# Mixture-of-experts passes split by choice: the first scatters partial rows, the second gathers them and finishes the output

### What is the reference?

```python
# q, k, v = projections of x @ Wp.T + bp; D = 1024, 16 heads
# each token attends to tokens i-1, i, i+1 of its sequence
x = _layernorm(x + attention(x) @ Wo.T + bo)
router_probs = sigmoid(x @ router_w.T)                 # E = 8 experts
top_w, sel = top_k(router_probs, 2)
top_w = top_w / (top_w.sum(-1) + 1e-20)
h = einsum('td,edw->etw', x, W1e)                      # W = 1024
y = einsum('etw,ewd->etd', square(relu(h)), W2e)
out = layernorm(x + sum over the two chosen experts of top_w * y)
```

### What does the change do?

The tokens' first choices and second choices get slots, tables and passes of their own: 39 passes (`NP = NT + E - 1`) each, 78 in all. A lane does 13 passes of first choices, then 13 of second choices in reverse order of the experts. A pass of first choices gathers its gates with its rows, VectorE computes `row + g1*y` from PSUM and GpSimd scatters 1,028 fp32 values per token (the row and g2) to `accd` by token. A pass of second choices gathers these rows, VectorE adds `g2*y` and computes the statistics, ScalarE normalises, and GpSimd scatters the output rows by token. Slots without a token carry an index beyond the bound in the scatters. The table and the indices of the second choices are computed on VectorE during passes 3 and 5. `yslot`, its stores, the step after the passes and the copies of y by ScalarE are gone; the x rows have 6 buffers instead of 4.

```diff
-LANE = 24
-NS = NL * LANE
+NP = NT + E - 1
+NS = 2 * NP
+LANE = NP // NL
+AW = 1028
...
+    def a_scatter(g, s):
+        g.wait_ge(o_ev, 2 * use_o["y", s] + 2)
+        g.indirect_dma_start(out=accd[:, :], out_offset=rows_of(xs_u, s),
+                             in_=ab[:, (s % AB) * AW:(s % AB + 1) * AW], in_offset=None,
+                             bounds_check=bnd_t, oob_is_err=False).then_inc(sc_a[s % AB], 16)
+
+    def a_gather(g, s):
+        n = s - NP
+        if n == 0:
+            for i in range(AB):
+                g.wait_ge(sc_a[i], 16 * ((NP + AB - 1 - i) // AB))
+        if n >= AG:
+            g.wait_ge(o_ev, 2 * use_o["y", s - AG] + 2)
+        g.indirect_dma_start(out=ag[:, (n % AG) * AW:(n % AG + 1) * AW], out_offset=None, in_=accd[:, :],
+                             in_offset=rows_of(xi_u, s), bounds_check=bnd_t,
+                             oob_is_err=True).then_inc(ld_ag[n % AG], 16)
...
         for s in range(NS):
-            lane, i = order[s]
-            if i + 1 < LANE:
-                w_gather(g, lane, i + 1, False)
-            if s >= 1:
-                lane, i = order[s - 1]
-                if i + 1 < LANE:
-                    w_gather(g, lane, i + 1, True)
+            if s in lane_next:
+                if order[lane_next[s]][1] >= NP:
+                    g.wait_ge(d_wi, 2)
+                g.wait_ge(j_mm, GA + 2 * s + 2)
+                w_gather(g, lane_next[s], False)
+            if s >= 1 and s - 1 in lane_next:
+                g.wait_ge(o_mm, 2 * use_o["y", s - 1] + 2)
+                w_gather(g, lane_next[s - 1], True)
             if s + 3 < NS:
                 x_gather(g, s + 3)
-        for i in range(3):
-            g.wait_ge(y_st[i], 16 * (NS // 3))
-        g.wait_ge(d_yi, 1)
-        for j in range(NT):
-            y_gather(g, j)
+            if 1 <= s <= NP:
+                a_scatter(g, s - 1)
+            if s >= NP:
+                a_gather(g, s)
+            if s >= NP + 2:
+                o_scatter(g, s - 2)
+        o_scatter(g, NS - 2)
+        o_scatter(g, NS - 1)
...
+    def dve_first_half(v, s):
+        a = ab[:, (s % AB) * AW:(s % AB + 1) * AW]
+        g = gt[:, (s % XG) * 2:(s % XG) * 2 + 2]
+        v.wait_ge(ld_gt[s % XG], 16 * (s // XG + 1))
+        if s >= AB:
+            v.wait_ge(sc_a[s % AB], 16 * (s // AB))
+        v.tensor_copy(a[:, 1024:1025], g[:, 1:2])
+        v.wait_ge(o_mm, 2 * use_o["y", s] + 2)
+        v.scalar_tensor_tensor(a[:, 0:1024], po, g[:, 0:1], c1024(xg, s % XG), ALU.mult, ALU.add).then_inc(o_ev, 2)
+
+    def dve_second_half(v, s):
+        n = s - NP
+        a = ag[:, (n % AG) * AW:(n % AG + 1) * AW]
+        r = c1024(r2, n % 2)
+        v.wait_ge(ld_ag[n % AG], 16 * (n // AG + 1))
+        if n >= 2:
+            v.wait_ge(n_o, n - 1)
+        v.wait_ge(o_mm, 2 * use_o["y", s] + 2)
+        v.scalar_tensor_tensor(r, po, a[:, 1024:1025], a[:, 0:1024], ALU.mult, ALU.add).then_inc(o_ev, 2)
+        v.drain()
+        dve_stats(v, r, bst2[:, (n % 2) * 12:(n % 2) * 12 + 12],
+                  mv2[:, (n % 2) * 8:(n % 2) * 8 + 8]).then_inc(n_ln, 1)
...
         for s in range(NS):
             if s + 1 < NS:
                 dve_sq(v, s + 1)
             if s + 2 < NS:
                 dve_xg(v, s + 2)
-            if s == 4:
-                dve_yslots(v)
...
+            if s == 3:
+                dve_table(v, 1)
+            if s == 5:
+                dve_index(v, 1)
+            if s < NP:
+                dve_first_half(v, s)
+            else:
+                dve_second_half(v, s)
```

More of the change, by code:

```diff
@@ L35, in tile_order @@
 def tile_order():
+    turns = [0, 0, 0, 1] + [2, 1, 0] * NP
     left = [LANE] * NL
-    order = []
-    for lane in [0, 0, 0, 1] + [2, 1, 0] * NS:
+    order, before = [], [None] * NL
+    for lane in turns:
         if left[lane]:
-            order.append((lane, LANE - left[lane]))
+            t = lane * LANE + LANE - left[lane]
             left[lane] -= 1
+            order.append((lane, t, before[lane]))
+            before[lane] = t
+    for i in range(LANE):
+        for lane in (2, 1, 0):
+            t = NP + lane * LANE + LANE - 1 - i
+            order.append((lane, t, before[lane]))
+            before[lane] = t
     return order
@@ L203, in build_program @@
     rv = sb("rv", [128, 12], F32)
[L204 to L217, removed]
+    pick = sb("pick", [128, 2 * NP], BF16)
+    at = sb("at", [128, 3 * NP], F32)
+    bt = sb("bt", [128, NP], F32)
+    same = sb("same", [128, NP], F32)
+    xg = sb("xg", [128, XG * 1024], BF16)
+    xgT = sb("xgT", [128, 2 * 1024], BF16)
+    hr = sb("hr", [128, 4 * 512], BF16)
+    a_sb = sb("a_sb", [128, 2 * 1024], BF16)
+    aT = sb("aT", [128, 2 * 1024], BF16)
+    gt = sb("gt", [128, XG * 2], F32)
+    ab = sb("ab", [128, AB * AW], F32)
+    ag = sb("ag", [128, AG * AW], F32)
     r2 = sb("r2", [128, 2 * 1024], F32)
-    ot = sb("ot", [128, 4 * 1024], F32)
+    ot = sb("ot", [128, OT * 1024], F32)
     bst2 = sb("bst2", [128, 2 * 12], F32)
@@ L236, in build_program @@
     b_z = sem("b_z")
[L237 to L240, removed]
+    j_mm = sem("j_mm")
+    j_ev = sem("j_ev")
+    ta_tr = sem("ta_tr")
+    ta_ev = sem("ta_ev")
+    tb_tr = sem("tb_tr")
+    tb_ev = sem("tb_ev")
+    o_mm = sem("o_mm")
+    o_ev = sem("o_ev")
     d_qk = sem("d_qk")
@@ L267, in build_program @@
     d_wi = sem("d_wi")
-    d_yi = sem("d_yi")
-    ld_xg = sems("ld_xg", 4)
+    d_gt = sem("d_gt")
+    st_gt = sem("st_gt")
+    ld_xg = sems("ld_xg", XG)
+    ld_gt = sems("ld_gt", XG)
     ld_w1 = sems("ld_w1", NL)
     ld_w2 = sems("ld_w2", NL)
[L272 to L275, removed]
     h_sq = sem("h_sq")
[L277 to L284, removed]
+    sc_a = sems("sc_a", AB)
+    ld_ag = sems("ld_ag", AG)
     n_ln = sem("n_ln")
     n_o = sem("n_o")
-    st_o = sems("st_o", 2)
-    bnd_x, bnd_w, bnd_y = (st.enter_context(nc.gpsimd.register(n)) for n in ("bnd_x", "bnd_w", "bnd_y"))
-    NA = NT + 2
+    sc_o = sems("sc_o", OT)
+    bnd_w = st.enter_context(nc.gpsimd.register("bnd_w"))
+    bnd_t = st.enter_context(nc.gpsimd.register("bnd_t"))
     PROJ = (ck, cv, cq)
@@ L298, in build_program @@
     gfirst = [0]
-    for a in range(NA):
+    for a in range(ATT):
         gfirst.append(gfirst[-1] + len(groups(a)))
     GA = gfirst[-1]
-    order = tile_order()
-    pos_in = {order[s]: s for s in range(NS)}
-    def tile_of(s):
-        return order[s][0] * LANE + order[s][1]
+    use_ta, use_tb, use_o = {("x", 0): 0}, {}, {}
+    for a in range(NT + 4):
+        if a + 1 < ATT:
+            use_ta["x", a + 1] = len(use_ta)
+        if a >= 4:
+            use_ta["r", a - 4] = len(use_ta)
+    for j in range(NT):
+        use_tb["m", j] = use_o["o", j] = j
+    for s in range(NS):
+        use_ta["g", s] = len(use_ta)
+        use_tb["a", s] = use_o["y", s] = NT + s
+    order = tile_order()
+    lane_next, lane_count = {}, {}
+    last, count = {}, [0] * NL
+    for s, (lane, t, before) in enumerate(order):
+        if lane in last:
+            lane_next[last[lane]] = s
+        last[lane] = s
+        count[lane] += 1
+        lane_count[s] = count[lane]
     def c512(t, i):
@@ L357, in x_gather @@
     def x_gather(g, s):
[L358 to L373, removed]
+        if s == NP:
+            g.wait_ge(d_xi, 2)
@@ L374, in w_gather, with o_scatter @@
+    def o_scatter(g, s):
+        n = s - NP
+        g.wait_ge(n_o, n + 1)
+        g.indirect_dma_start(out=out_h[:, :], out_offset=rows_of(xs_u, s),
+                             in_=c1024(ot, n % OT), in_offset=None,
+                             bounds_check=bnd_t, oob_is_err=False).then_inc(sc_o[n % OT], 16)
+    def w_gather(g, s, second):
+        lane, t, before = order[s]
         dst, src, done = (w2s, w2b, ld_w2) if second else (w1s, w1b, ld_w1)
@@ L407, in gpsimd_program @@
         x_load(g, 3)
-        g.wait_ge(x_tr, 1)
+        g.wait_ge(ta_tr, 1)
         g.dma_start(out=xh, in_=x_hi).then_inc(ld_xh[1], 16)
         c = 0
-        for a in range(NA + 4):
+        for a in range(NT):
             if a % 2 == 1 and XP <= (a + 3) // 2 < NT // 2:
@@ L464, in sync_program @@
                          ).then_inc(st_rn[m % 3], 16)
[L465 to L484, removed]
+        sp.wait_ge(d_gt, NG)
+        sp.dma_start(out=gatd.rearrange("(p j) k -> p (j k)", j=NT), in_=gts).then_inc(st_gt, 16)
     def fbank(n):
@@ L637, in pe_rank, with pe_pick @@
             pe.wait_ge(d_ps, grp)
-        if grp >= 1:
             pe.wait_ge(d_acc, 2 * grp - 1)
         for jj in range(4):
-            dst = pr[:, 64 + jj * 8:72 + jj * 8]
-            pe.matmul(dst, tri, mb[:, jj * 8:(jj + 1) * 8], start=True, stop=False)
-            mm = pe.matmul(dst, ones, macc[:, jj * 8:(jj + 1) * 8], start=False, stop=True)
-        mm.then_inc(k_mm, 1)
-        if grp == NG - 1:
-            pe.matmul(pr[:, 96:104], ones, macc[:, 32:40], start=True, stop=True).then_inc(k_mm, 1)
+            dst = pr[:, 64 + jj * 16:80 + jj * 16]
```

(201 more changed lines are left out.)

360 lines of the change are left out of this document (148 added, 212 removed).

### What did one profiled run look like?

How to read it: one execution, slowest core, us unless ns; L and a number is a source line. 1 busy time by engine, 2 the same in 40 slices (tenths; PEclk the granted TensorE clock), 3 DMA queues, 4 the chain that set the end, 5 groups by cost and what they waited for, 6 DMA issues and landing times.

```text
span 1658.1 us, 23580 instructions; the slowest of 8 cores (1634.6 to 1658.1 us)
## 1 busy us (share of the span) xinstructions
PE 1301.2 (78%) x7641; PEld 630.9 (38%) x7641; DVE 752.3 (45%) x1509; ACT 603.5 (36%) x1003; POOL 341.7 (21%) x374
## 2 busy tenths in 40 slices
PE   1997999999999999997428999999999999900000
PEld 0443444444444444443213555455455555400000
DVE  0111376778787878787421212111112111156776
ACT  0221344444444444443102444344444444323233
POOL 1000111100000100000022333333333343143331
PEclk9997999999999999999558999999999999955555
DMA  9561999865555657100053473536436353289997
GB/s 142 81 99 11 113 182 130 110 98 77 77 77 77 93 69 104 30 14 13 13 176 111 152 257 101 192 101 243 155 109 201 112 194 101 89 279 292 300 300 249
DMA packets 81634, 220.68 MB, mean 133 GB/s; under 512 B 24550, under 2 KB 24934, under 8 KB 76908
## 3 DMA queue, kind: packets, MB, share of 16 engines
q0 software_dynamic: 61344, 143.56, 43.3%
q1 hardware_dynamic: 20172, 75.61, 13.0%
HBM read 473.70 MB, written 96.47 MB: 344 GB/s over the span
## 4 chain that ended last, share of the span: by engine, by line
PE 69%; DMA 11%; DVE 8%; ACT 4%; issue 4%; DVEq 2%; ACTq 1%; POOL 0%; SPq 0%; POOLq 0%
PE ps_j L566 17%; PE ps_o L690 14%; PE ps_j L667 14%; PE ps_o L589 7%; DMA rg<-r1n_hbm 5%; PE ps_j L510 3%; DMA xg<-r1n_hbm,xidx_u 2%; ACT r1n L777 2%; PE ps_ta L654 2%; PE ps_j L563 2%; PE ps_o L510 2%; DMA wx<-wqt 2%; PE ps_tb L678 2%; DVE r L1179 2%; DVE r L1181 2%
## 5 line engine op out<-in xcount | busy, mean ns | idle before, releaser
L667 PE MATMUL ps_j<-w_l,xgT 128*128 128x512 bf16 x1152 | 264.5, 383 | 21.1 <-DMA w_l<-w1b,widx_u 21.1
L1141 DVE TENSOR_TENSOR a_sb<-hr 128x512 bf16<-128x512 bf16 x144 | 61.3, 426 | 479.2 <-ACT hr L862 479.2
L690 PE MATMUL ps_o<-w_l,aT 128*128 128x512 bf16 x1152 | 261.3, 380 | 2.3 <-ACT aT L834 1.5
L667 PEld LDWEIGHTS ps_j<-w_l,xgT 128*128 128x128 bf16 x1152 | 110.7, 99 | 143.4 <-issue 26.8
L862 ACT ACTIVATE hr<-ps_j 128x512 bf16<-128x512 f32 x144 | 86.0, 597 | 200.5 <-PE ps_j L667 200.5
L841 ACT COPY ysb<-ps_o 128x512 f32<-128x512 f32 x144 | 84.3, 586 | 200.5 <-PE ps_o L690 200.5
L690 PEld LDWEIGHTS ps_o<-w_l,aT 128*128 128x128 bf16 x1152 | 110.0, 98 | 122.4 <-issue 3.8
L566 PE MATMUL ps_j<-ck,xT 128*128 128x512 bf16 x544 | 130.4, 383 | 0.0
L589 PE MATMUL ps_o<-wo,mixT 128*128 128x512 bf16 x512 | 125.2, 389 | 0.0
L566 PE MATMUL ps_j<-cv,xT 128*128 128x512 bf16 x544 | 123.0, 379 | 0.0
L566 PE MATMUL ps_j<-cq,xT 128*128 128x512 bf16 x512 | 121.6, 380 | 0.0
(11 more groups left out here) (178 smaller groups left out, 1616.4 us busy)
## 6 DMA issues: line engine op xcount, KB each, us to landing
yslot<-ysb SPq DMA_DIRECT2D x72, 512.0 KB
w1b<-w POOLq DMA_DIRECT2D x32, 512.0 KB, 21.6
w2b<-w POOLq DMA_DIRECT2D x32, 512.0 KB, 22.0
out<-ot SPq DMA_DIRECT2D x16, 1024.0 KB
x_r<-xs POOLq DMA_DIRECT2D x16, 512.0 KB, 9.1
r1n_hbm<-r1n SPq DMA_DIRECT2D x16, 512.0 KB, 13.2
rg<-r1n_hbm SPq DMA_DIRECT2D x32, 256.0 KB
wp_sb<-wp POOLq DMA_DIRECT2D x1, 2048.0 KB, 19.0
```

The costliest lines, as they stand in the source:

```text
L667: mm = pe.matmul(pj[n % 3], xt[:, kc * 128:(kc + 1) * 128], w1s[lane][:, kc * 1024 + hf * 512:kc * 1024 + hf * 512 + 512], start=(kc == 0) ...
L690: mm = pe.matmul(c512(po, hf), at_[:, kc * 128:(kc + 1) * 128], w2s[lane][:, kc * 1024 + hf * 512:kc * 1024 + hf * 512 + 512], start=(kc = ...
```

### How long did it take before?

| | |
|---|---|
| median of 3 runs | 1656.11 us (1653.74 to 1666.24) |
| profiled execution, its time | 1659.73 us |
| profiled execution, span of its slowest core | 1658.1 us |
| PE busy | 1301.2 us (78%) |
| DVE busy | 752.3 us (45%) |
| ACT busy | 603.5 us (36%) |
| POOL busy | 341.7 us (21%) |
| moved by DMA | 220.68 MB, mean 133 GB/s |

### Did it help?

The edit saved 4.5% of the run time.

The changed kernel is faster: the ratio of its times to those of the kernel before is 0.9552, with a 95% interval of 0.9515 to 0.9588. The kernel before has a median of 1657.85 us in this comparison, so that is about 1583 us, some 74 us less, where 1525 us was predicted.

A forecast was written before the change was run, and what follows sets the result against it. The prediction took TensorE to bound the kernel until the experts end, then memory: 1656 - 210 + 47 + 12 + 5 + 5 - 5 + 15 = 1525 us, 8 times in 10 within 1502 to 1575.

The forecast's parts named there:

- The direction: Whole kernel: chances 0.95 faster by over 1%, 0.03 within 1%, 0.02 slower.
- the large term: After the last expert matmul: the 210 us in which TensorE stands still come off the path.
- the sum's allowance for stalls inside the passes: Waits added to the passes: 5 us between phases, 5 us for second-choice routing, 15 us for gathers behind weight loads.
- The pass keeps its period: Expert passes: added VectorE work fits, under 5 us of 7.80, ScalarE loses two copies, so each stays at 7.80 us.
- Six passes more for 47 us: Expert loop: 78 passes instead of 72, at 7.80 us each, add 47 us.
- 12 us behind the last: After the last pass: one tile's combine, statistics, normalising and scatter remain, about 12 us.
- 5 us saved ahead of the first: Before the experts: the routing table gets shorter, -5 us.
- three stall terms: Within the passes: 5 us at the phase change, 5 us for second-choice routing, 15 us for gathers behind weight loads.
- the turn between the phases: Between first and second choices: the first gather of partial rows waits for the last scatter, 5 us.
- the second table: Routing table for second choices, computed on VectorE within a pass: 5 us.
- The term for weight loads: Second phase: a gather queued behind a 2 MB weight load comes some 1 us late at each of 14 loads, 15 us.

### Why was the prediction wrong?

The prediction said 1525 us, in a range of 1502 to 1575; the kernel takes about 1583 us. The direction and the large term were right. The step that failed is the sum's allowance for stalls inside the passes: 25 us, of which 15 for gathers behind weight loads and nothing for the partial rows' own traffic, where about 80 us were lost.

- **Main cause of the gain, right.** The prediction took the 210 us at the end off the path. The 210 us after the last expert matmul, in which TensorE stood still and the two results of each token were gathered and combined, are off the path. From the end of the last matmul to the end of the span are now 18 us on the core that sets the end.
- **The pass keeps its period, right where nothing is late.** Combining, statistics and normalising fit under TensorE's 7.80 us: a pass of either phase that waits for nothing still takes 7.80 us, with a combine of 1.28 us in each.
- **Six passes more for 47 us, 12 us behind the last, 5 us saved ahead of the first, together right.** With every weight load after the first of each lane left out, and the scatters and gathers of partial rows too, the kernel took 1501.92 us (1501.84 to 1502.53), and the prediction's sum without its three stall terms is 1656 - 210 + 47 + 12 - 5 = 1500 us. That they agree within 2 us is in part luck. The tail is 18 us in the changed kernel and 15.5 in that one, against 12, and some 2 us of the table are in it; against them, the kernel before lost 9 us in the passes of its slowest core, which the sum carried along and that kernel does not lose. The first pass does start 5 us earlier (850.3 against 855.4 us, medians of the cores).
- **The stalls, wrong: 25 us forecast, about 80 measured.** The prediction gave 5 us to the turn between the phases (the first gather of partial rows waits for the last scatter), 5 us to the second table and 15 us to gathers behind weight loads. On the slowest core the passes lost 24.6 us in the first phase and 55.5 us in the second. The turn and the table were put too high: on eight cores that lost least with no repeated loads they cost 1 to 4 and 2 us. The term for weight loads failed: it put about 1 us on each load of the second phase, and leaving every repeated load out took off 43 us on one chip (1581 to 1538 us) and 50 us by the ratios against the changed kernel on another. Some 11 to 13 us of that are the first phase's, for which the prediction had nothing. And it put nothing on the partial rows' own traffic: leaving their scatters and gathers out as well took off another 36 us, to 1502 us.
- **Why a load costs more than 1 us.** The prediction worked with an average rate, 260 GB/s over the second phase, and the average was no limit: it was 200 GB/s with the DMA engines 65% busy. (It also counted 1.3 MB a pass beside the x rows; a scatter and a gather of 0.5 MB each are 1.05 MB, and 1.3 MB with the x rows.) Much of the price is how far ahead a gather is issued. The partial rows of a pass can land at most 7.3 us after their issue, or TensorE waits, and take 5.8 us in the median on a core with few waits; the x rows have 9.5 us; a gather of partial rows issued behind two loads of 2 MB, of two lanes, landed 19.88 us later. Gathering partial rows two passes earlier alone changed nothing (1581 us), since TensorE then waited 37.6 us for x rows instead of 22.1. With the partial rows gathered two passes and the x rows one pass earlier, the same bytes took 1550 to 1564 us, at a ratio of 0.9397 (0.9346 to 0.9447) against 0.9552 (0.9515 to 0.9588) for the change as it is. That recovers about 26 us; what makes up the rest of the loads' 43 to 50 us was not shown.

The Trainium skill, DMA: Bandwidth & Descriptors, section "Two DMAs through the same engine are not ordered", says that within one queue of a DMA engine descriptors start in order. The trace agrees: the 19.88 us gather was issued behind two weight loads in the software queue, whose 257 large packets moved before it landed, and the waits for partial rows fell from 160.0 to 9.5 us on core 5 when they were issued earlier.

The Trainium skill, HBM Reference, section "Specifications (TRN2)", gives a core about 358 GB/s when both cores of a pair stream. In the worst 40 us of core 5 the engines were busy all the time at 340 GB/s, which is near it; no run here shows that the share, and not the core's own engines, set that rate.

- **The slowest core, not foreseen.** The prediction reckoned one core for all. Before, cores lay within 1635 to 1658 us; with the change, cores 0 to 4 ended at 1545 to 1558 us and core 5 at 1582, and the metric takes that one. Without partial rows and repeated loads all eight lay within 1495.5 to 1500.4 us. With the partial rows back, cores 0 to 3 of that chip lost 19 to 37 us in their passes and cores 4 to 7 only 2 to 3; on another chip it was the other die, 14 to 33 us against 3 to 6. Why one die is struck is open: in the slow passes ScalarE starts 4 us after the transposes that it waits for, and the profile names no transfer there. Scatters alone are enough for a loss (17.4 us on one core in the first phase, where nothing of the partial rows is gathered, and 1.9 without them); what the gathers add was not taken apart.
- **Not separated either:** why the kernel before lost only 1 to 9 us in its passes although it also loaded every expert. It gathered x rows with the same lead, but stored y over another queue and changed experts less often per pass; no run tells the two apart.

### What carries over to other kernels?

Moving a memory-bound tail under a compute-bound loop can pay most of its length: here the tail fell from 210 to 18 us for 47 us of added passes. But of these 145 us only 74 were gained, since the transfers that went with it made the loop wait. Price a shared queue by all that can stand ahead of a gather at once and by how long before its use each gather is issued, not by the average rate; and when one of two late gathers is cured and nothing moves, look at which wait took its place before giving the theory up. Sum for the slowest core, and look at the traces of several, as one half of the chip can lose what the other does not.

### What did the runs show of the hardware?

- With the same program and no repeated loads, one half of a chip's cores ended at 1518 to 1534 us and the other at 1499 to 1504 us, and which half it was changed from chip to chip; with the scatters and gathers of partial rows taken out all ended within 5 us on one chip and within 9 us on another.
- By the profile's packets the 16 DMA engines of one core moved up to 482 GB/s in a single slice of 1.3 us; over 40 us it was 340 GB/s at a busy share of 1.00.
- A combine from PSUM with an SBUF operand took 1.28 us for 128x1024 fp32, as the one with both operands in SBUF before.
